# GpSimd casts the last two tiles of the second weight to fp8; VectorE casts four in place of six

## The chip, the cores and the metric

One Trainium2 chip, one program on 8 of its cores, no communication between them. Each core computes four of the 32 sequences, and reads all of x because a maximum over everything is needed. The metric is the device time of the slowest core in microseconds (us), taken as the median of the runs of a kernel.

## The reference, cut to what matters

x has 32 sequences of 128 tokens by 1024. Two linear layers follow each other:

```python
# first layer: full-precision product plus a rank-16 adapter chosen by sequence
h = einsum('btd,od->bto', x, W) + s_b * einsum(einsum(x, A[idx]), B[idx])
# second layer: both operands rounded to fp8 on a scale taken from global maxima
x_scale = max|h| / (448 * 0.8)
w_scale = max(max|h|, max|weight|) / (448 * 0.8)
h_dq = fp8(h / x_scale) * x_scale
w_dq = fp8(weight / w_scale) * w_scale
out  = x + einsum('bsd,od->bso', h_dq, w_dq) + bias
```

Neither scale is known before max|h| over all 32 sequences is known, so nothing of the rounding of h or of the second weight can start earlier.

## The kernel before, in words

Every core computes h for all 32 sequences in fp16, searches the token with the largest value, recomputes that one exactly, and spreads the maximum over the partitions (line 761, PE). Its own four sequences are made exact meanwhile by added products (`corr`, line 659). This takes some 198 us of the 228. The change lies in the stage behind it, where the second layer is done:

- VectorE (`dve`) works out the scales: `inv[:, 1:2]` is the inverse scale of the second weight, one number repeated on the 128 partitions (line 1288). Line 1292 writes `wide`, a flag that says whether a weight is too large for a plain cast, and signals `wide_ready`. With these inputs the flag is 0 and the branches `is_wide == 0` run.
- The second weight lies in SBUF as float32, `weight_f`, 8 tiles of 128 partitions by 1024. Each tile is multiplied by the inverse scale and written as fp8 (`weight_q8`). ScalarE casts tiles 0 and 1 (`CAST_BY_ACT = 2`, line 966). VectorE casts the other six at line 1314: one (`CAST_FIRST = 1`) ahead of its work on h of sequence 0, five behind it.
- h is rounded to the fp8 grid by sequences 0 to 3 (`quantise_h`): ScalarE makes two products (lines 938 and 939), VectorE adds and subtracts a magic number (lines 1300 and 1302, both reading `magic` and `h_own` in SBUF), which gives `q`. VectorE then signals `quantised`. Ahead of that, at line 1184, it adds a correction in PSUM to `h_own` of sequence 1.
- TensorE (`pe`) runs a fixed order. `turn_q(0)` (line 770) transposes q of sequence 0 as soon as it is there, then come the last four correction tiles (line 659), then `products2` (line 791): the first half of sequence 0 over 8 weight tiles, waiting with `cast_ready(k)` for each tile; `turn_q(1)`; the second half of sequence 0; `turn_q(2)`; sequence 1; `turn_q(3)`; sequences 2 and 3. Each `turn_q(j)` waits for `quantised >= j + 1`. ScalarE copies each transposed block out of PSUM (line 957).
- GpSimd (`pool`) has in this stage only four DMAs (line 468) that add rows of x onto the bias in `res`. Each waits for the bias to land. VectorE scales the products and adds `res` (line 1335), and SyncE (`sp`) stores the result (line 401).

Each engine works through its instructions in the order of the program. Earlier in the kernel GpSimd has elementwise work too: it scales W to fp16 (line 412), B (line 422), and adds squares of W (line 444), while VectorE works on other tiles.

Of the kernel before, what the change touches and what calls it, by code (L numbers as in the profile page):

```python
# [17 lines left out]
P = 128  # L18
D = 1024
KT = D // P  # L20
# [77 lines left out]

CAST_BY_ACT = 2
CAST_FIRST = 1  # L100


def adaln_ffn(nc, x_t, x_rows, idx, W, wb_rows, A, B, scal_row, scal_col, consts, block_fold, weight, bias, out):
    f32, f32r, bf16 = mybir.dt.float32, mybir.dt.float32r, mybir.dt.bfloat16
    i32, u32, fp8, fp16 = mybir.dt.int32, mybir.dt.uint32, mybir.dt.float8e4, mybir.dt.float16
    ALU, ACT, AX = mybir.AluOpType, mybir.ActivationFunctionType, mybir.AxisListType
# [4 lines left out]
    def at(name, kib, shape, dt):  # L111
        return nc.alloc_sbuf_tensor_at(name, shape, dt, offset=base + int(kib * KiB))
# [59 lines left out]
    weight_f = at("weight_f", 64, [P, KT, D], f32)  # L172
    weight_q8 = at("weight_q8", 96, [P, KT, D], fp8)
# [8 lines left out]
    def small(name, cols, dt=f32, parts=P, size=4):  # L182
        place = top[0]
        top[0] += (cols * size + 31) // 32 * 32 / KiB
        return at(name, place, [parts, cols], dt)
# [47 lines left out]
    inv = small("inv", 2)  # L233
# [16 lines left out]
    def h_at(turn):  # L250
# [3 lines left out]
    sem = nc.alloc_semaphore  # L254
# [47 lines left out]

    corr_done, corrected, magic_ready, rounded, quantised = (
        sem("corr_done"), sem("corrected"), sem("magic_ready"), sem("rounded"), sem("quantised"))
    wide_ready, cast_by_act, cast_by_dve = sem("wide_ready"), sem("cast_by_act"), sem("cast_by_dve")
    wide_magic_ready, wide_rounded, wide_quantised = (
        sem("wide_magic_ready"), sem("wide_rounded"), sem("wide_quantised"))
    q_turned, q_t_ready, out_done, out_ready, stored = (
# [11 lines left out]
    def halves():  # L320
        return [(h, slice(h * HALF, (h + 1) * HALF)) for h in range(2)]
# [16 lines left out]
    with nc.Block() as blk:  # L338
# [65 lines left out]
        @blk.gpsimd  # L404
        def _(pool):
            nc.gpsimd.memset(ones[:, :], 1.0).then_inc(ones_set, 1)
            for what, n in START:
                if what == "w" or what == "f":
                    if n == 0:
                        pool.wait_ge(w_first_landed, 16)  # L410
                    pool.wait_ge(w_landed[n], 16)
                    nc.gpsimd.tensor_scalar(w_16[:, n, :], w_land[:, n, :], HALF_SCALE, None, ALU.mult).then_inc(w_16_ready, 1)  # L412
                elif what == "a":
                    pool.wait_ge(a_landed, 16)
                    nc.gpsimd.tensor_scalar(a_16[:, :, :], a_land[:, :, :], HALF_SCALE, None, ALU.mult).then_inc(a_16_ready, 1)


            pool.wait_ge(b_landed, 16)
            pool.wait_ge(small_landed, 16 * 3)
            pool.wait_ge(h_ready, PER_CHUNK)  # L420
            pool.wait_ge(squared, 2)
            nc.gpsimd.tensor_scalar(b_16[:, :], b_land[:, :], s_col[:, 0:1], B_SCALE, ALU.mult, ALU.mult).then_inc(b_16_ready, 1)
            pool.wait_ge(b_16_ready, 1)
            for half, hs in halves():
                nc.gpsimd.dma_start(b_rows[half * ROWS:(half + 1) * ROWS, :], b_16[:, hs]).then_inc(b_rows_stored, 16)

            def gather_b(c, pair):
                if c == FOLD[0]:
                    pool.wait_ge(b_rows_stored, 32)
                    pool.wait_ge(packed_rows_ready, 2)  # L430
                else:
                    pool.wait_ge(h_ready, PER_CHUNK * (c - 1) + 2 * pair + 2)
                n = (c * PER_CHUNK) // 2 + pair
                nc.gpsimd.indirect_dma_start(b_packed[pair][:, :], None, b_rows,  # L434
                                             bass.IndirectOffsetOnAxis(ap=packed_rows[:, n:n + 1], axis=0)
                                             ).then_inc(b_packed_landed[pair], 16)

            def add_w_squares(k):
                pool.wait_ge(w_squared, k + 1)
                if k == 0:  # L440
                    nc.gpsimd.tensor_copy(w_sq_sum[:, :], w_sq[:, 0, :]).then_inc(w_sq_added, 1)
                else:
                    pool.wait_ge(w_sq_added, k)
                    nc.gpsimd.tensor_tensor(w_sq_sum[:, :], w_sq_sum[:, :], w_sq[:, k % 2, :],  # L444
                                            ALU.add).then_inc(w_sq_added, 1)

            for c in range(1, OWN - 1):
                for pair in range(2):
                    gather_b(c + 1, pair)
                    if c <= PAIRS:  # L450
                        add_w_squares(2 * (c - 1) + pair)


            pool.wait_ge(cand_row_ready, 1)
            nc.gpsimd.indirect_dma_start(cand_x[:, 0:D], None, x_rows,  # L455
                                         bass.IndirectOffsetOnAxis(ap=cand_row[:, 0:1], axis=0)
                                         ).then_inc(cand_landed, 16)

            pool.wait_ge(cand_at_ready, 1)
            nc.gpsimd.indirect_dma_start(cand_w[:, :], None, wb_rows,  # L460
                                         bass.IndirectOffsetOnAxis(ap=cand_top8_at[:, 0:1], axis=0)
                                         ).then_inc(cand_w_landed, 16)


            for j in range(PER_CHUNK):
                row = OWN * N + (j - 1) * SEQ if j else 0
                pool.wait_ge(res_landed[j], 16)
                nc.gpsimd.dma_start(res[j][:, :], x_rows[row:row + SEQ, :],
                                    accum_op=ALU.add).then_inc(res_ready[j], 16)

        @blk.tensor
        def _(pe):
# [324 lines left out]
            def cast_ready(k):  # L797
                if k < CAST_BY_ACT:
                    pe.wait_ge(cast_by_act, k + 1)
                else:  # L800
                    pe.wait_ge(cast_by_dve, k - CAST_BY_ACT + 1)

# [7 lines left out]
            with pe.If(is_wide == 0):  # L810
                products2(weight_q8, cast_ready)
# [4 lines left out]
        def _(act):  # L816
# [119 lines left out]
            def magic_of(i, source, to, column):  # L936

                nc.scalar.activation(magic[:, i % 2, :], source, ACT.Abs, scale=inv_magic[:, column:column + 1])  # L938
                return nc.scalar.activation(to, source, ACT.Copy, scale=minus_inv[:, column:column + 1])

            def quantise_h(j):
                if j == 0:
                    act.wait_ge(part_saved, 1)
                elif j == 1:
                    act.wait_ge(corrected, 1)
                elif j == 2:
                    act.wait_ge(part_saved, 3)
                else:
                    act.wait_ge(corr_done, 3)
                if j >= 2:  # L950
                    act.wait_ge(quantised, j - 1)
                exact_h = h_ps[CORR_TURN[3] % HBUFS][:, :] if j == 3 else h_own[:, j, :]
                magic_of(j, exact_h, h_own[:, j, :], 0).then_inc(magic_ready, 1)

            def copy_q_t(j):
                act.wait_ge(q_turned, j + 1)
                nc.scalar.activation(q_t[:, j, :, :].rearrange("p k t -> p (k t)"), side[:, :],
                                     ACT.Copy).then_inc(q_t_ready, 1)
# [10 lines left out]
            with act.If(is_wide == 0):  # L969
# [4 lines left out]
                copy_q_t(0)  # L974
                quantise_h(2)
            with act.If(is_wide == 1):
                quantise_h(1)
                act.wait_ge(quantised, 2)
                for k in range(KT):
                    if k >= 2:  # L980
                        act.wait_ge(wide_quantised, k - 1)
                    magic_of(k, weight_f[:, k, :], weight_f[:, k, :], 1).then_inc(wide_magic_ready, 1)
                act.wait_ge(wide_quantised, KT)
                copy_q_t(0)
                quantise_h(2)
# [6 lines left out]
        def _(dve):  # L992
# [312 lines left out]
            def quantise_h(j):  # L1305
                round_on_grid(j, h_own[:, j, :], q[:, j, :], magic_ready, rounded, quantised)
# [5 lines left out]
            def cast(first, last):  # L1312
                for k in range(first, last):
                    nc.vector.tensor_scalar(weight_q8[:, k, :], weight_f[:, k, :], inv[:, 1:2], None,  # L1314
                                            ALU.mult, saturate=False).then_inc(cast_by_dve, 1)

            with dve.If(is_wide == 0):
                cast(CAST_BY_ACT, CAST_BY_ACT + CAST_FIRST)
                quantise_h(0)
                cast(CAST_BY_ACT + CAST_FIRST, KT)  # L1320
                quantise_h(1)
            with dve.If(is_wide == 1):
                quantise_h(0)
                quantise_h(1)
                for k in range(KT):
                    round_on_grid(k, weight_f[:, k, :], weight_q[:, k, :], wide_magic_ready, wide_rounded, wide_quantised)
# [63 lines left out]
```

## Time and profile before

| | us |
|---|---|
| median of 3 runs (lowest, highest) | 230.12 (230.07, 258.41) |
| the profiled execution: its own time | 230.05 |
| the profiled execution: span of its slowest core, core 2 | 227.9 |
| outside the span | 2.15 |
| spans of the eight cores | 224.3 to 227.9 |
| busy on core 2: TensorE, VectorE, ScalarE, GpSimd | 207.2, 144.5, 107.9, 63.0 |

The span runs from the first to the last instruction of a core. All rows are of core 2 unless their group says another. Engines are named PE (TensorE matmul), PEld (TensorE weight load), DVE (VectorE), ACT (ScalarE), POOL (GpSimd), SP (SyncE); PEclk is the granted TensorE clock as a share of 2.4 GHz. The profile prints `weight_q` for the fp8 view of the same memory.

### The profile page before, as it was taken

To read this page: it belongs to the slowest core of one execution; us is meant where nothing else is said; L and a number is where in the kernel's file an instruction comes from. 1 tells how busy PE (TensorE), PEld (TensorE's weight loads), DVE (VectorE), ACT (ScalarE), POOL (GpSimd) and SP (SyncE) were. 2 spreads that over 40 slices of the span, in tenths; PEclk is the share of its full clock that TensorE was granted. 3 is DMA by queue.
4 is the path that set the end of the run, shared out by engine and by line. 5 is a ranking of instruction groups with operands and counts; after the bars stand their busy time and mean duration, and the time that the engine had idled before them with its cause. 6 is when DMAs were issued, how large, how long until landed. Compare 5 with 4: busy or idle time off the path is not lost.

```text
span 227.9 us, 2676 instructions; the slowest of 8 cores (224.3 to 227.9 us)
## 1 busy us (share of the span) xinstructions
PE 207.2 (91%) x1004; PEld 123.3 (54%) x1004; DVE 144.5 (63%) x218; ACT 107.9 (47%) x106; POOL 63.0 (28%) x41
## 2 busy tenths in 40 slices
PE   0289999999999999999998997999999999797992
PEld 0258877544444444444443443588888797474441
DVE  0067865918867547677629777953785452499762
ACT  2457665395494963973943385300400320195610
POOL 0299992040545505505502100000001001007000
PEclk9999999999999999999999999999999999999999
DMA  4899999129999992182191000000002003068995
GB/s 72 286 302 347 348 316 320 55 35 350 275 319 308 339 312 95 26 276 112 29 342 46 23 3 0 0 0 3 0 0 91 2 3 109 4 216 208 193 283 211
DMA packets 11538, 35.68 MB, mean 157 GB/s; under 512 B 1792, under 2 KB 2304, under 8 KB 11520
## 3 DMA queue, kind: packets, MB, share of 16 engines
q1 hardware_dynamic: 9504, 30.54, 40.7%
q0 software_dynamic: 1440, 4.79, 9.5%
q10 hardware_dynamic: 576, 0.11, 0.5%
q8 instruction: 11, 0.18, 0.4%
q14 instruction: 7, 0.06, 0.1%
HBM read 33.07 MB, written 2.36 MB: 155 GB/s over the span
## 4 chain that ended last, share of the span: by engine, by line
PE 68%; DVE 12%; DMA 7%; ACT 4%; issue 3%; SPq 3%; DVEq 0%; ACTq 0%
PE h_ps L527 31%; DMA w_land<-in_W 7%; PE h_ps L529 7%; PE h_ps L659 7%; PE h_ps L791 4%; PE side L506 4%; DVE tok_max L1047 3%; DVE weight_q L1314 2%; PE h_ps L727 2%; PE side L511 2%; DVE h_own L1300 2%; SPq L352 1%; ACT x_hi L827 1%; PE h_ps L546 1%; DVE q L1302 1%
## 5 line engine op out<-in xcount | busy, mean ns | idle before, releaser
L527 PE MATMUL h_ps<-w,x 128*128 128x512 f16 x384 | 86.7, 379 | 0.3 <-DVE tok_max L1047 0.3
L527 PEld LDWEIGHTS h_ps<-w,x 128*128 128x128 f16 x384 | 37.0, 98 | 45.6 <-issue 1.1
L1047 DVE TENSOR_REDUCE tok_max<-h_ps 128x1 f32<-128x1024 f32 x29 | 34.9, 1220 | 22.4 <-PE h_ps L546 19.3
L529 PE MATMUL h_ps<-w_hi,x_hi 128*128 128x512 f32 x112 | 29.2, 407 | 10.6 <-ACT w_hi L858 10.0
L835 ACT ACTIVATE sq<-x 128x2048 bf16<-128x2048 f16 x12 | 22.9, 1906 | 24.8 <-DVE sq_sum L1053 24.8
L529 PEld LDWEIGHTS h_ps<-w_hi,x_hi 128*128 128x128 f32 x112 | 21.5, 195 | 16.3 <-issue 11.9
L412 POOL TENSOR_SCALAR w<-w_land 128x1024 f16<-128x1024 f32 x8 | 23.0, 2898 | 9.2 <-DMA w_land<-in_W 9.2
L827 ACT ACTIVATE x<-x_land 128x1024 f16<-128x1024 f32 x24 | 24.0, 1046 | 2.5 <-DMA x_land<-in_x_t 2.4
L434 POOL DMA_INDIRECT b_packed<-b_rows,packed_rows x10 | 10.3, 1025 | 47.3 <-PE h_ps L546 41.1
L1052 DVE TENSOR_TENSOR sq<-sq 128x1024 bf16<-128x1024 bf16 x16 | 17.3, 1078 | 5.3 <-ACT sq L835 5.3
L444 POOL TENSOR_TENSOR w_sq_sum<-w_sq_sum,w_sq 128x1152 bf16<-128x1152 bf16 x7 | 16.9, 2407 | 2.9 <-ACT w_sq L841 2.8
L791 PE MATMUL h_ps<-weight_q,q_t 128*128 128x512 fp8e4 (+1 forms) x64 | 13.6, 366 | 0.0
L1070 DVE TENSOR_TENSOR w_lo<-w_land,w_hi 128x1024 fp32r<-128x1024 f32 x8 | 11.3, 1419 | 3.6 <-ACT w_hi L846 3.6
L659 PE MATMUL h_ps<-w_lo,x_hi 128*128 128x512 f32 x48 | 12.4, 400 | 1.3 <-issue 1.3
L455 POOL DMA_INDIRECT cand_x<-in_x_rows,cand_row x1 | 0.9, 944 | 43.7 <-DVE cand_row L1161 43.7
L659 PE MATMUL h_ps<-w_hi,x_lo 128*128 128x512 f32 x48 | 11.9, 397 | 0.0
L506 PE MATMUL side<-x,a 128*128 128x512 f16 x48 | 11.4, 380 | 0.0
L835 ACT ACTIVATE sq<-x_hi 128x2048 bf16<-128x2048 f32 x4 | 7.6, 1905 | 7.7 <-DVE sq_sum L1053 7.7
L659 PEld LDWEIGHTS h_ps<-w_lo,x_hi 128*128 128x128 f32 x48 | 8.7, 188 | 3.6 <-issue 1.9
L659 PEld LDWEIGHTS h_ps<-w_hi,x_lo 128*128 128x128 f32 x48 | 8.8, 188 | 2.0 <-issue 0.2
L1088 DVE TENSOR_REDUCE weight_maxima<-weight_f 128x1 f32<-128x1024 f32 x8 | 9.7, 1216 | 0.2
L938 ACT ACTIVATE magic<-h_own,inv_magic 128x1024 bf16<-128x1024 f32 x3 | 3.4, 1141 | 12.8 <-DVE minus_inv L1283 12.8
(195 smaller groups left out, 271.1 us busy)
## 6 DMA issues: line engine op xcount, KB each, us to landing
x_land<-in_x_t SPq DMA_DIRECT2D x31, 512.0 KB, 7.4
weight_f<-in_weight SPq DMA_DIRECT2D x8, 512.0 KB, 14.2
w_land<-in_W SPq DMA_DIRECT2D x7, 512.0 KB, 14.2
res<-in_bias SPq DMA_DIRECT2D x4, 512.0 KB, 8.1
res<-in_x_rows POOLq DMA_DIRECT2D x4, 512.0 KB, 9.3
out<-res SPq DMA_DIRECT2D x7, 256.0 KB, 4.5
x_land<-in_x_t SPq DMA_DIRECT2D x2, 256.0 KB, 7.4
w_land<-in_W SPq DMA_DIRECT2D x2, 256.0 KB, 8.2
```

Of the source, the lines that this page charges most:

```text
L412: nc.gpsimd.tensor_scalar(w_16[:, n, :], w_land[:, n, :], HALF_SCALE, None, ALU.mult).then_inc(w_16_ready, 1)
L444: nc.gpsimd.tensor_tensor(w_sq_sum[:, :], w_sq_sum[:, :], w_sq[:, k % 2, :], ALU.add).then_inc(w_sq_added, 1)
L506: last = nc.tensor.matmul(ax_ps, a_16[:, k, :], x_16[:, b, k, :], start=k == 0, stop=k == KT - 1)
L527: nc.tensor.matmul(ps[:, hs], x_16[:, c % 2, k, tok(j)], w_16[:, k, hs], start=k == 0, stop=False)
L529: nc.tensor.matmul(ps[:, hs], x_hi[:, k, tok(j)], w_hi[:, k, hs], start=k == 0, stop=False)
L659: product = nc.tensor.matmul(ps[:, hs], x_part, w_part[:, k, hs], start=n == 0 and j not in ON_TOP, stop=n == TILES_PER_SEQ - 1, skip_grou ...
L791: last = nc.tensor.matmul(ps, q_t[:, j, k, :], weights[:, k, part], start=k == 0, stop=k == KT - 1)
L827: nc.scalar.activation(to, x_land[:, 2 * p:2 * p + 2, :], ACT.Copy).then_inc(x_hi_ready, 1)
L835: nc.scalar.activation(sq[:, :, :], rounded_x, ACT.Square).then_inc(squared, 1)
L1047: nc.vector.tensor_reduce(tok_max[:, n:n + 1], h, AX.X, ALU.max, apply_absolute_value=True).then_inc(screened, 1)
L1052: then(nc.vector.tensor_tensor(sq[:, 0:2, :], sq[:, 0:2, :], sq[:, 2:4, :], ALU.add))
L1070: nc.vector.tensor_tensor(w_lo[:, k, :], w_land[:, k, :], w_hi[:, k, :].bitcast(f32), ALU.subtract).then_inc(w_lo_ready, 1)
```

## The change

GpSimd waits for `wide_ready` and casts tiles 6 and 7 as a product of the tile with the inverse scale repeated along the row. VectorE casts tiles 2 to 5. PE waits for tiles 6 and 7 on a semaphore of GpSimd. In the branch for wide weights, which does not run here, ScalarE and VectorE wait for GpSimd first.

```diff
+CAST_BY_POOL = 2
@@ gpsimd, behind the gather of cand_w, ahead of the four DMAs onto res
+            pool.wait_ge(wide_ready, 1)
+            for k in range(KT - CAST_BY_POOL, KT):
+                nc.gpsimd.tensor_tensor(weight_q8[:, k, :], weight_f[:, k, :], inv[:, 1:2].broadcast_to([P, D]),
+                                        ALU.mult, saturate=False).then_inc(cast_by_pool, 1)
@@ tensor, cast_ready
                 if k < CAST_BY_ACT:
                     pe.wait_ge(cast_by_act, k + 1)
+                elif k >= KT - CAST_BY_POOL:
+                    pe.wait_ge(cast_by_pool, k - (KT - CAST_BY_POOL) + 1)
                 else:
                     pe.wait_ge(cast_by_dve, k - CAST_BY_ACT + 1)
@@ scalar
             with act.If(is_wide == 1):
+                act.wait_ge(cast_by_pool, CAST_BY_POOL)
                 quantise_h(1)
@@ vector
             with dve.If(is_wide == 0):
                 cast(CAST_BY_ACT, CAST_BY_ACT + CAST_FIRST)
                 quantise_h(0)
-                cast(CAST_BY_ACT + CAST_FIRST, KT)
+                cast(CAST_BY_ACT + CAST_FIRST, KT - CAST_BY_POOL)
                 quantise_h(1)
             with dve.If(is_wide == 1):
+                dve.wait_ge(cast_by_pool, CAST_BY_POOL)
                 quantise_h(0)
```

## Rows read from the trace of the kernel before

**Rows 1.** The head of the page.

```profile
span 227.9 us, 2676 instructions; the slowest of 8 cores (224.3 to 227.9 us)
```

**Rows 2.** Timeline, 199 to 213 us: start, duration, engine, line, operation.

```profile
199.37 0.21 DVE L1292 TENSOR_SCALAR wide<-weight_peak,inv 128x1 int32<-128x1 f32 x1
...
199.74 1.22 DVE L1184 TENSOR_TENSOR h_own<-h_ps,h_own 128x1024 f32<-128x1024 f32 x1
...
200.88 0.74 DVE L1314 TENSOR_SCALAR weight_q<-weight_f,inv 128x1024 fp8e4<-128x1024 f32 x1
...
201.54 1.22 DVE L1300 SCALAR_TENSOR_TENSOR h_own<-magic,h_own 128x1024 f32<-128x1024 bf16 x1
...
202.79 1.23 DVE L1302 SCALAR_TENSOR_TENSOR q<-magic,h_own 128x1024 bf16<-128x1024 bf16 x1
...
203.94 3.40 DVE L1314 TENSOR_SCALAR weight_q<-weight_f,inv 128x1024 fp8e4<-128x1024 f32 x5
...
204.08 0.62 PE L770 MATMUL side<-ident_bf,q 128*128 128x128 bf16 x8
...
205.86 3.40 POOL L468 DMA_DIRECT2D res<-in_x_rows  x3 [16.36 <-DMA res<-in_bias]
...
206.45 1.90 PE L791 MATMUL h_ps<-weight_q,q_t 128*128 128x512 fp8e4 x8
207.00 1.14 ACT L939 ACTIVATE h_own<-h_own,minus_inv 128x1024 f32<-128x1024 f32 x1
...
208.50 1.22 DVE L1302 SCALAR_TENSOR_TENSOR q<-magic,h_own 128x1024 bf16<-128x1024 bf16 x1
...
209.78 0.62 PE L770 MATMUL side<-ident_bf,q 128*128 128x128 bf16 x8 [1.44 <-DVE q L1302]
```

**Rows 3.** The chain that ended last, in order of time: start, duration, what.

```profile
212.80 3.45 PE h_ps L791 x16
...
216.70 6.05 PE h_ps L791 x32
```

**Rows 4.** Groups by form, GpSimd alone: busy us, mean ns of one, idle before.

```profile
L412 POOL TENSOR_SCALAR w<-w_land 128x1024 f16<-128x1024 f32 x8 | 23.0, 2898 | 9.2 <-DMA w_land<-in_W 9.2
L444 POOL TENSOR_TENSOR w_sq_sum<-w_sq_sum,w_sq 128x1152 bf16<-128x1152 bf16 x7 | 16.9, 2407 | 2.9 <-ACT w_sq L841 2.8
...
L422 POOL TENSOR_SCALAR b<-b_land,s_col 128x1024 f16<-128x1024 f32 x1 | 1.1, 1122 | 12.2 <-ACT sq L835 12.2
```

**Rows 5.** Line 1052 of VectorE: durations ns min/median/max.

```profile
L1052 DVE TENSOR_TENSOR sq<-sq x16: 677/692/2196, 44.7 to 149.5; 128x1024 bf16<-128x1024 bf16 x16
```

**Rows 6.** Timeline of core 0, 60 to 63 us.

```profile
60.01 0.69 DVE L1015 TENSOR_TENSOR xa<-side,sel 128x512 f16<-128x512 f32 x1 [0.50 <-PE side L506]
60.06 2.37 POOL L444 TENSOR_TENSOR w_sq_sum<-w_sq_sum,w_sq 128x1152 bf16<-128x1152 bf16 x1 [2.76 <-ACT w_sq L841]
60.62 2.36 DVE L1052 TENSOR_TENSOR sq<-sq 128x1024 bf16<-128x1024 bf16 x1
```

**Rows 7.** Timeline, 57 to 60 us.

```profile
57.33 2.20 DVE L1052 TENSOR_TENSOR sq<-sq 128x1024 bf16<-128x1024 bf16 x1
57.80 1.16 POOL L441 COPY w_sq_sum<-w_sq 128x1152 bf16<-128x1152 bf16 x1
```

**Rows 8.** Timeline, 26 to 31 us, and a copy at 173 us.

```profile
26.51 1.23 DVE L1070 TENSOR_TENSOR w_lo<-w_land,w_hi 128x1024 fp32r<-128x1024 f32 x1 [1.01 <-ACT w_hi L846]
26.92 3.44 POOL L412 TENSOR_SCALAR w<-w_land 128x1024 f16<-128x1024 f32 x1
27.71 2.00 DVE L1093 TENSOR_TENSOR a_lo<-a_land,a_hi 128x1024 fp32r<-128x1024 f32 x1
...
29.72 0.75 DVE L1123 CAST ident_bf<-consts_sb 128x128 bf16<-128x128 f32 x1
...
173.28 0.23 DVE L1168 COPY cand_mask<-cand_s 128x128 f32<-128x128 f32 x1
```

**Rows 9.** Stage by stage: PE, PEld, DVE, ACT, POOL busy, PEclk, DMA share, GB/s.

```profile
201.78:206.44 4.66, 4.56 (x26) 3.33 (x24) 4.63 (x6) 4.66 (x6) 0.58 (x1) 1.00 1.02 366
```

More of the change, by code:

```diff
@@ L304, in adaln_ffn @@
         sem("corr_done"), sem("corrected"), sem("magic_ready"), sem("rounded"), sem("quantised"))
-    wide_ready, cast_by_act, cast_by_dve = sem("wide_ready"), sem("cast_by_act"), sem("cast_by_dve")
+    wide_ready, cast_by_act, cast_by_dve, cast_by_pool = (
+        sem("wide_ready"), sem("cast_by_act"), sem("cast_by_dve"), sem("cast_by_pool"))
     wide_magic_ready, wide_rounded, wide_quantised = (
```

## The prediction

> **What bounds the kernel now.** I read the head of the page first: 227.9 us of span [rows 1], inside a time of 230.05 us, so 2.15 us lie around it. The median of the runs, 230.12, is 0.07 above that execution; I sum against 230.05 and let the difference stand. Then I read the timeline of the last stage, because nothing of the change happens before `wide` is written. VectorE writes it at 199.37 + 0.21 = 199.58 [rows 2]. From there VectorE is busy without a gap: correction 199.74, one cast 200.88, the two steps of q of sequence 0 until 202.79 + 1.23 = 204.02, five casts 203.94 to 207.34, two steps for sequence 1 until 208.50 + 1.22 = 209.72 [rows 2]. TensorE hangs on it twice. It turns q of sequence 0 at 204.08, right behind 204.02. Then it does its own work (four correction tiles, 8 products) until 206.45 + 1.90 = 208.35 and sits idle for 1.44 us until q of sequence 1 is there; it turns it at 209.78 [rows 2]. Behind that the chain is almost wholly TensorE's: 3.45 and 6.05 us of products [rows 3]. So the stage is set by the moment at which VectorE hands over q of sequence 1, and a microsecond there is a microsecond at the end.
>
> **What is removed.** Two VectorE casts. Five take 3.40 us and one 0.74 [rows 2], so each further one costs (3.40 - 0.74) / 4 = 0.665, two 1.33 us. Alone this would bring q of sequence 1 to 208.39, and TensorE to its turn at about 208.45 where it now comes at 209.78. TensorE is free at 208.35, so nearly all of the 1.33 us would count.
>
> **What is added.** Two GpSimd products of 128x1024 with two inputs. No row has float32 inputs of this form. The nearest is the two-input sum of line 444, 1152 columns, 2.37 us when undisturbed [rows 6]: 2.37 x 1024 / 1152 = 2.11 us each. From below, the one-input operation of line 422 takes 1.12 us; from above, that of line 412 takes a mean of 2.90, disturbed ones among them: the slow one of 3.44 us has VectorE in its way [rows 4, 8], and without it the other seven average (23.0 - 3.44) / 7 = 2.79. I take 2.11, because the number of inputs is the same, and keep 1.12 and 2.79 as ends. Start: wide is ready at 199.58, and GpSimd has been idle since before [rows 2]; with about 0.15 us to react it starts at 199.75 and ends at 199.75 + 4.22 = 203.97.
>
> Here stands a sentence by itself: the Trainium skill (GPSIMD Engine Reference, section 3.1) gives 4497 ns for a float32 two-input add of 2048 columns, of which half, 2.25 us, is an estimate for one of ours; with it the sum below would come out 0.28 us higher, and nothing else in it would change.
>
> **Where the two engines meet.** This is the main term. On core 0, GpSimd's sum runs from 60.06 to 62.43, and VectorE's product of line 1052, which starts at 60.62, takes 2.36 us where its median is 0.69 [rows 5, 6]. It ends at 62.98, which is 0.55 behind GpSimd's end: it did no work until GpSimd was about done. On core 2 the same instruction starts at 57.33, ahead of GpSimd's copy, and ends at 59.53, 0.57 behind the copy's end of 58.96 [rows 7]. So VectorE, once waiting, was even passed by another GpSimd instruction. It goes both ways: GpSimd's 3.44 us at 26.92 stretch over a VectorE instruction already running from 26.51 [rows 8].
>
> Do the VectorE instructions of this stage belong to the kinds that wait? Lines 1300 and 1302 read two tiles in SBUF like line 1052: yes. The cast of line 1314 reads one tile. It writes 1024 columns in 0.74 us where line 1184 needs 1.22 [rows 2], so it moves two elements in the time of one. The small cast at 29.72 reads one tile too, and took 0.75 us, against 0.23 for a copy of as many columns, ending at 30.47, next to GpSimd's end of 30.36 [rows 8]. I take the cast as waiting. Line 1184 reads one operand from PSUM and one from SBUF, as line 1015 on core 0 does: 0.69 us beside a GpSimd sum that itself was not stretched [rows 6]. I take it as free; if it waits as well, its 1.22 us come on top.
>
> The row shows a wait through to GpSimd's end [rows 6]. The Trainium skill (SBUF — State Buffer, section "Who interferes with whom") calls this a lock held for the whole instruction and has it fall on VectorE instructions with two SBUF inputs and on those in a two-port mode, tensor_scalar among them. By that rule the cast waits, which is what I took from the small cast; were it only the two-input ones that waited, the cast would run beside GpSimd and line 1300 would wait from 201.54 to 203.85, 2.31 us, which gives 1.0 us net and 231.0 us.
>
> **The sum.** The cast, ready at 200.88, gets its turn near 203.97 - 0.12 = 203.85: 2.97 us late. If VectorE gets in between the two GpSimd products instead, line 1300 waits for the second one, and q of sequence 0 is late by the same. So q of sequence 0 comes at 204.02 + 2.97 = 206.99 in either order. Then three casts in place of five: q of sequence 1 at 209.72 + 2.97 - 1.33 = 211.36, which is 1.64 us later than now. TensorE turns sequence 0 at about 207.05 and needs from there 208.35 - 204.08 = 4.27 us to the end of its first products: 211.32. It meets q of sequence 1 with no idle time. The 1.44 us of idle have moved ahead of the first turn and grown to about 3 us. Everything behind moves by 1.64: ScalarE's products for sequence 2, done at 208.14 now [rows 2], hang on q of sequence 0 and come at 211.1, still ahead of VectorE. 230.05 + 1.64 = 231.7 us.
>
> **Edits at nothing.** The new waits of TensorE for tiles 6 and 7: needed some 1.4 us behind the start of the first products, about 210.8, against 203.97. GpSimd's four DMAs stand behind its casts; the first is issued at 205.86 because the bias lands then [rows 2], 1.9 us behind the casts. With casts of 2.79 us the end is 205.33, still ahead. If this cover went, `res` of sequence 0 would be late, and VectorE's last step, some 10 us later, would wait. The waits in the branch for wide weights are not run. The weight tiles have long been in SBUF.
>
> **The rivals.**
> - No exclusion between this pair of forms: then only the 1.33 us are left, 228.7 us. For it: float32 and broadcast forms have no row, and VectorE's two-input work beside line 412 was mostly not stretched, 1.23 us at 26.51 [rows 8]. Against it: the waits in which the GpSimd form was the two-input one or a copy [rows 6, 7].
> - Short GpSimd products, 1.12 us each as line 422 [rows 4], because one operand is a single repeated number. They end at 201.99; the cast waits 1.0 us; net 1.0 - 1.33 = -0.3, 229.7 us. This is the way in which it ends on the other side: below (1.33 + 1.25) / 2 = 1.3 us for one product, the waiting is less than the casts saved.
> - Long products of 2.79 us, as line 412: end at 205.33, wait 4.33, net 3.0, 233.1 us. A correction that waits too lands near it: 1.64 + 1.2, 232.9 us.
> - TensorE's clock. It is granted at 1.00, the level of 2.4 GHz, through the stage now, with 4.56 us busy out of 4.66 [rows 9]; the new idle of 3 us is longer than any in this stage. If the clock falls to 1.2 GHz for the work of 4.27 us between the two turns, that takes as long again: 231.7 + 4.3 = 236.0 us. No row shows the lower level, so it gets little.
>
> **How the numbers follow.** Forecast as worked out, 0.62; long products or a waiting correction 0.15; short products 0.08; no exclusion 0.09; the clock 0.04; GpSimd far slower on fp8 output than any row shows 0.02. The range 229.3 to 233.6 leaves out no exclusion, the clock and the last, 0.15 in all. A difference of 2%, 4.6 us, is about what a measurement of this kernel can tell from no change: faster than 225.5 us by no case, 0.01; slower than 234.7 with the clock or a very slow GpSimd, 0.05; within, 0.94.
>
> **What would show it.** Right: two GpSimd products near 2.1 us from about 199.75; the first VectorE cast (or line 1300) stretched by 2 to 3 us, with its end some 0.6 us behind a GpSimd product; the first turn of q idle for about 3 us and the second without idle; later rows 1.6 us later, measured from the write of `wide`. Wrong: casts and lines 1300 and 1302 at their old durations beside a running GpSimd product, or products shorter than 1.3 us, or a granted clock below 1.00 after the first turn.

## The result, and the profile after

| | before | after |
|---|---|---|
| median | 230.12 us | 232.49 us (5 runs, 230.81 to 260.87) |
| ratio, 95% interval | | 1.0078 [1.0044, 1.0113] |
| profiled execution, its own time | 230.05 | 230.81 |
| span of its slowest core | 227.9 | 228.5 |

The ratios leave disturbed executions out, in which the clock of a whole die is lower; the medians are of all. The change makes the kernel slower by 0.8%, some 1.8 us; the whole interval lies above 1 and well within 2%.

The cores reach the end of `wide` at different times, between 196 and 202 us in these runs. So I compare stages: from the end of the `wide` instruction to the end of the last product of VectorE (line 1335, now 1347). On core 2 before this is 223.66 + 0.48 - 199.58 = 24.56 us; over the eight cores it is 24.56 to 24.62.

The timeline of the last stage on core 3, the slowest of the profiled execution after, answers to [rows 2]. The start and the duration come first.

```profile
199.38 0.21 DVE L1303 TENSOR_SCALAR wide<-weight_peak,inv 128x1 int32<-128x1 f32 x1
...
199.75 1.23 DVE L1195 TENSOR_TENSOR h_own<-h_ps,h_own 128x1024 f32<-128x1024 f32 x1
...
200.90 1.23 DVE L1325 TENSOR_SCALAR weight_q<-weight_f,inv 128x1024 fp8e4<-128x1024 f32 x1
...
202.05 2.91 DVE L1311 SCALAR_TENSOR_TENSOR h_own<-magic,h_own 128x1024 f32<-128x1024 bf16 x1
...
204.99 1.23 DVE L1313 SCALAR_TENSOR_TENSOR q<-magic,h_own 128x1024 bf16<-128x1024 bf16 x1
206.13 2.09 DVE L1325 TENSOR_SCALAR weight_q<-weight_f,inv 128x1024 fp8e4<-128x1024 f32 x3
206.27 0.62 PE L778 MATMUL side<-ident_bf,q 128*128 128x128 bf16 x8 [2.30 <-DVE q L1313]
...
206.70 2.09 PE L667 MATMUL h_ps<-w_lo,x_hi 128*128 128x512 f32 x8
...
208.64 1.90 PE L799 MATMUL h_ps<-weight_q,q_t 128*128 128x512 fp8e4 x8
...
209.40 1.23 DVE L1313 SCALAR_TENSOR_TENSOR q<-magic,h_own 128x1024 bf16<-128x1024 bf16 x1
...
210.68 0.62 PE L778 MATMUL side<-ident_bf,q 128*128 128x128 bf16 x8
...
224.56 0.48 DVE L1347 SCALAR_TENSOR_TENSOR res<-side,rescale,res 128x256 f32<-128x256 f32 x1 [0.39 <-PE side L799]
```

GpSimd's two products, its engine alone on the same core: the pair, and the second by itself.

```profile
199.68 4.20 POOL L469 TENSOR_TENSOR weight_q<-weight_f,inv 128x1024 fp8e4<-128x1024 f32 x2 [9.99 <-DVE wide L1303]
...
201.53 2.34 POOL L469 TENSOR_TENSOR weight_q<-weight_f,inv 128x1024 fp8e4<-128x1024 f32 x1
```

What these rows show: the cast at 200.90 takes 1.23 where it took 0.74. Line 1311 takes 2.91 where it took 1.22, and ends 1.08 behind GpSimd's end of 203.88. The correction beside the first product is not stretched. TensorE, which had 0.1 us of idle time ahead of its first turn and 1.44 us ahead of its second, now has 2.30 ahead of the first and 0.1 ahead of the second. From the end of `wide`, 199.59, q of sequence 0 is there after 6.63 us (before: 4.44), q of sequence 1 after 11.04 (before: 10.14), and the stage ends after 25.45, against 24.56: 0.9 us.

That accounts for half of the 1.8 us. The rest has to do with other cores. Core 5 of the same execution, timeline and then stretches of 2 us (the granted clock, PEclk, stands behind the busy times of the five engines, before the DMA share):

```profile
205.02 0.62 PE L778 MATMUL side<-ident_bf,q 128*128 128x128 bf16 x8 [2.27 <-DVE q L1313]
205.45 3.66 PE L667 MATMUL h_ps<-w_lo,x_hi 128*128 128x512 f32 x8
...
210.69 0.61 PE L778 MATMUL side<-ident_bf,q 128*128 128x128 bf16 x8
```

```profile
202.00:204.00 2.00, 0.75 (x4) 0.28 (x2) 1.97 (x2) 1.90 (x2) 2.00 (x3) 1.00 0.99 305
204.00:206.00 2.00, 0.98 (x10) 0.89 (x11) 2.00 (x3) 0.32 (x1) 1.54 (x2) 0.88 1.15 152
206.00:208.00 2.00, 2.00 (x6) 1.61 (x5) 2.00 (x3) 2.00 (x3) 1.26 (x2) 0.50 0.81 162
208.00:210.00 2.00, 2.00 (x8) 0.84 (x8) 1.97 (x3) 0.78 (x1) 0.00 (x0) 0.77 1.07 195
210.00:212.00 2.00, 2.00 (x16) 1.13 (x15) 1.71 (x2) 0.66 (x1) 0.00 (x0) 1.00 1.06 211
```

TensorE's clock was granted at 1.00, fell to 0.50, the level of 1.2 GHz, within a microsecond of TensorE's new start at 205.02, and was back at 1.00 by 210 us. The eight correction products take 3.66 us in place of 2.09. The stage is 26.66 us. Cores 5 and 7 were so; the other six were not, and their stages are 25.42 to 25.45.

### The profile page after: what moved, and what is told of

Same layout as the page of the kernel before. It is cut to its first block, busy times and chain, and to the rows that moved or that the text cites. A ratio compares the mean times of both kernels' runs of the same rounds, so it can differ in the third digit from the quotient of the medians.

```text
span 228.5 us, 2676 instructions; the slowest of 8 cores (225.4 to 228.5 us)
## 1 busy us (share of the span) xinstructions
PE 208.8 (91%) x1004; PEld 124.4 (54%) x1004; DVE 144.1 (63%) x216; ACT 108.0 (47%) x106; POOL 67.7 (30%) x43
## 4 chain that ended last, share of the span: by engine, by line
PE 72%; DVE 10%; DMA 7%; ACT 4%; SPq 3%; issue 3%; DVEq 0%; ACTq 0%
PE h_ps L535 31%; PE h_ps L667 8%; PE h_ps L537 7%; DMA w_land<-in_W 7%; PE h_ps L799 6%; PE side L514 4%; DVE tok_max L1058 3%; PE h_ps L735 2%; PE side L519 2%; SPq L354 1%; ACT x_hi L837 1%; PE h_ps L554 1%; DVE h_own L1311 1%; PE h_ps L580 1%; SPq L350 1%
## 5 line engine op out<-in xcount | busy, mean ns | idle before, releaser
L414 POOL TENSOR_SCALAR w<-w_land 128x1024 f16<-128x1024 f32 x8 | 23.5, 2949 | 7.4 <-DMA w_land<-in_W 7.4
L1063 DVE TENSOR_TENSOR sq<-sq 128x1024 bf16<-128x1024 bf16 x16 | 16.7, 1044 | 5.3 <-ACT sq L845 5.3
L667 PE MATMUL h_ps<-w_lo,x_hi 128*128 128x512 f32 x48 | 13.9, 437 | 1.4 <-issue 1.4
L667 PEld LDWEIGHTS h_ps<-w_lo,x_hi 128*128 128x128 f32 x48 | 9.7, 210 | 4.1 <-issue 2.1
L856 ACT ACTIVATE w_hi<-w_land 128x1024 fp32r<-128x1024 f32 x7 | 7.4, 1060 | 5.8 <-DMA w_land<-in_W 5.8
```

What stands on the lines that cost most here:

```text
L667: product = nc.tensor.matmul(ps[:, hs], x_part, w_part[:, k, hs], start=n == 0 and j not in ON_TOP, stop=n == TILES_PER_SEQ - 1, skip_grou ...
L1063: then(nc.vector.tensor_tensor(sq[:, 0:2, :], sq[:, 0:2, :], sq[:, 2:4, :], ALU.add))
```

## The experiments

My theory had two parts by now. First, GpSimd's products and VectorE's casts and magic steps exclude each other, and the wait is larger than the two casts saved. Second, the gap that this opens ahead of TensorE's first turn lets the clock fall on some cores. Stage lengths below are from the same two instructions as above. "Undisturbed" means a core whose granted clock stays at 1.00 through the stage. Where no ratio is given, too few executions were left for one.

**The products alone, the saving alone.** e1 adds the two products to the kernel before, into spare memory:

```diff
+            pool.wait_ge(wide_ready, 1)
+            for k in range(2):
+                nc.gpsimd.tensor_tensor(spare[:, k, :], weight_f[:, KT - 2 + k, :], inv[:, 1:2].broadcast_to([P, D]),
+                                        ALU.mult, saturate=False)
```

> The kernel before, with the two GpSimd products added into spare memory; VectorE keeps its six casts. If exclusion between the engines is the cause, the first cast takes 1.23 us and line 1300 (two tiles read) 2.9 us as in the changed kernel, q of sequence 0 is 2.2 us late and so is q of sequence 1, since nothing is saved: about 232.3 us, and a granted clock that falls between the first and the second turn costs nothing, because 1.4 us of idle still stand in front of the second. If GpSimd's work is not the cause (another wait of the change), the time stays at 230.1.

Measured: 231.4 and 231.5 us in two executions, beside 230.0 for the kernel before. Stage 26.74 to 26.84 us on all cores, 2.2 more than before; the time grew by 1.4, where I had expected 2.2, and two executions are too few to say whether that differs. q of sequence 0 after 6.61 to 6.63 us, q of sequence 1 after 12.32 to 12.42. The clock fell on five of the eight cores in this stage, and their stage was not longer: the others have 1.45 to 1.53 us of idle time ahead of TensorE's second turn, and on the fallen ones the slower products took this time up. The VectorE and GpSimd rows of core 1:

```profile
196.76 4.20 POOL L468 TENSOR_TENSOR spare<-weight_f,inv 128x1024 fp8e4<-128x1024 f32 x2 [10.01 <-DVE wide L1298]
...
197.98 1.23 DVE L1320 TENSOR_SCALAR weight_q<-weight_f,inv 128x1024 fp8e4<-128x1024 f32 x1
...
199.13 2.91 DVE L1306 SCALAR_TENSOR_TENSOR h_own<-magic,h_own 128x1024 f32<-128x1024 bf16 x1
```

The same 1.23 and 2.91 appear with nothing else of the change in the kernel. VectorE waits for no semaphore of these products, so the wait is not one of the program.

e2 takes the products out of the changed kernel. Tiles 6 and 7 are not cast, and TensorE multiplies with tiles 4 and 5 once more:

```diff
-            pool.wait_ge(wide_ready, 1)
-            for k in range(KT - CAST_BY_POOL, KT):
-                nc.gpsimd.tensor_tensor(...)
-                            ... weights[:, k, part],
+                            ... weights[:, k if k < KT - CAST_BY_POOL else k - CAST_BY_POOL, part],
```

> The changed kernel without GpSimd's products: tiles 6 and 7 of the second weight are not cast, and TensorE takes tiles 4 and 5 a second time in their place. This is the saving alone. By the sum of the prediction q of sequence 1 comes 1.33 us earlier and the time is about 228.8 us, with the clock at 1.00 on all cores. If TensorE were the bound behind the first turn in any case, it stays near 230.

Measured: 228.9 and 229.4 us, beside 230.0; stage 23.23 to 23.26, which is 1.32 less than before; q of sequence 1 after 8.83 us. The saving is as large as worked out. The two parts add up: 24.56 + 2.19 - 1.32 = 25.43, the stage of the changed kernel.

**Fewer, later, and without reading.** e4 changes `CAST_BY_POOL` to 1.

> The changed kernel with one tile on GpSimd and five on VectorE. Exclusion: the first cast waits 0.5 us for the one product (1.23 in place of 0.74), line 1311 is not stretched, one cast (0.665) is saved, so q of sequence 1 is 0.2 us earlier than before: 229.9 us. The gap of TensorE ahead of the first turn is 0.6 us, no fall of the clock. If each product costs as much as it did in pairs on average (1.1 us), q of sequence 1 is 0.4 us late: 230.5.

Measured: median 230.02, ratio 0.9985 [0.9959, 1.0011]; stage 24.38 to 24.44; q of sequence 1 after 9.96 to 10.02. Core 1:

```profile
200.09 1.89 POOL L469 TENSOR_TENSOR weight_q<-weight_f,inv 128x1024 fp8e4<-128x1024 f32 x1 [9.97 <-DVE wide L1303]
...
201.30 1.23 DVE L1325 TENSOR_SCALAR weight_q<-weight_f,inv 128x1024 fp8e4<-128x1024 f32 x1
202.45 1.21 DVE L1311 SCALAR_TENSOR_TENSOR h_own<-magic,h_own 128x1024 f32<-128x1024 bf16 x1
```

The one product takes 1.89 us, stretches the cast to 1.23 and leaves line 1311 at 1.21. So 0.49 us of waiting against 0.665 saved: a gain of 0.15 us in the stage, which the time cannot show. That each product costs an equal share of the 2.19 us, which would have made q of sequence 1 later, is ruled out.

e6 holds the products back:

```diff
             pool.wait_ge(wide_ready, 1)
+            pool.wait_ge(quantised, 1)
```

> The changed kernel, with GpSimd's two products held back until q of sequence 0 is done. Exclusion: q of sequence 0 is on time (4.4 us behind the write of wide), the later casts and line 1311 or 1313 wait, and as nothing of GpSimd's 4.2 us lies beside the correction any more, q of sequence 1 is later than in the changed kernel: 12.0 to 12.4 us behind wide in place of 11.0, the stage 26.5 to 26.9 us. If the products only disturb the instruction at which they start, q of sequence 1 comes at 10 us or earlier.

Measured: 233.95 and 234.26 us, beside 230.8; ratio 1.0148 [1.0088, 1.0207]. q of sequence 0 on time, q of sequence 1 after 12.09 us, undisturbed stages 26.51 to 26.59; three cores with the clock at 0.50 took 27.7 to 29.0. Core 1:

```profile
202.11 5.35 DVE L1326 TENSOR_SCALAR weight_q<-weight_f,inv 128x1024 fp8e4<-128x1024 f32 x3
...
202.34 4.57 POOL L470 TENSOR_TENSOR weight_q<-weight_f,inv 128x1024 fp8e4<-128x1024 f32 x2 [14.69 <-DVE q L1314]
```

Three casts take 5.35 us in place of 2.09. The cost follows the products wherever they stand: q of sequence 1 is 3.26 us behind that of e2 here, 2.19 in the changed kernel. It is larger where the correction, which does not wait, does not lie beside them.

This run also bears on the clock. TensorE has no gap ahead of its first turn. It waits 1.6 us for a weight tile, does three products, and waits 1.57 us for q of sequence 1. On core 6 the second turn already runs at half speed, 1.03 us in place of 0.62; the last row is the stretch of 2 us behind it:

```profile
209.68 0.82 PE L800 MATMUL h_ps<-weight_q,q_t 128*128 128x512 fp8e4 x3 [1.64 <-DVE weight_q L1326]
212.07 1.03 PE L779 MATMUL side<-ident_bf,q 128*128 128x128 bf16 x8 [1.57 <-DVE q L1314]
```

```profile
212.00:214.00 2.00, 1.93 (x11) 1.27 (x12) 1.97 (x3) 0.86 (x1) 0.76 (x1) 0.50 0.98 188
```

e7 leaves the kernel before as it is and adds writing alone:

```diff
+            pool.wait_ge(wide_ready, 1)
+            for k in range(3):
+                nc.gpsimd.memset(spare[:, k, :], 0.0)
```

> The kernel before, and GpSimd writes zeros to spare memory at the point of the two products: three memsets of 1024 columns, no reading. If what is shared is a read path alone, neither the cast (0.74) nor lines 1295 and 1297 (1.22) are stretched. If the cast needs the write path too, and the two-input instructions only the read path, the first cast is stretched to the end of a memset and the two-input ones stay at 1.22. If the engines exclude each other in all work, everything is stretched and q of sequence 0 is as late as with the products.

Measured: one execution, 231.9 us beside 230.8; its slowest core was also late with `wide`, at 201.7. Stage 24.96 to 25.17 us on six cores, 25.85 on two. Core 1, one of the two, and then the same three rows of core 0, one of the six:

```profile
197.96 2.73 POOL L468 MEMSET spare<- 128x1024 bf16 x3 [9.98 <-DVE wide L1297]
...
199.19 2.04 DVE L1319 TENSOR_SCALAR weight_q<-weight_f,inv 128x1024 fp8e4<-128x1024 f32 x1
...
201.15 1.20 DVE L1305 SCALAR_TENSOR_TENSOR h_own<-magic,h_own 128x1024 f32<-128x1024 bf16 x1
```

```profile
200.96 3.28 POOL L468 MEMSET spare<- 128x1024 bf16 x3 [10.25 <-DVE wide L1297]
...
202.19 1.15 DVE L1319 TENSOR_SCALAR weight_q<-weight_f,inv 128x1024 fp8e4<-128x1024 f32 x1
203.26 1.21 DVE L1305 SCALAR_TENSOR_TENSOR h_own<-magic,h_own 128x1024 f32<-128x1024 bf16 x1
```

The cast waits for a memset, the two-input instruction does not: on core 0 it runs at 1.21 us from 203.26, beside the third memset, which ends at 204.24. The Trainium skill (SBUF — State Buffer, "Who interferes with whom") says that a two-input VectorE instruction meets GpSimd's reads and not an instruction that only writes, while an instruction in a two-port mode contends with GpSimd. These rows agree with that if the cast is in such a mode. The two outcomes of the cast, 1.15 on six cores and 2.04 on two, differ in whether it got in ahead of the last memset or behind it. What decides this stays open.

Not every GpSimd instruction keeps VectorE waiting to its end, though. In the kernel before, core 2, a two-input instruction of VectorE runs unstretched inside a one-input scaling by GpSimd:

```profile
15.60 2.76 POOL L412 TENSOR_SCALAR w<-w_land 128x1024 f16<-128x1024 f32 x1
16.63 1.23 DVE L1070 TENSOR_TENSOR w_lo<-w_land,w_hi 128x1024 fp32r<-128x1024 f32 x1 [0.90 <-ACT w_hi L846]
```

The prediction cites the Trainium skill (SBUF — State Buffer, "Who interferes with whom") for a lock held for the whole instruction; for this GpSimd form the rows do not show one. What is shown here holds for two-input products and memsets.

**The gap and the clock.** e5 has no products on GpSimd. Its gap is made by a wait: TensorE turns q of sequence 0 only when VectorE has made its fifth cast:

```diff
+            pe.wait_ge(cast_by_dve, 5)
             turn_q(0)
```

> The kernel before, without any work of GpSimd, but TensorE turns q of sequence 0 only when VectorE has cast tile 6 (its fifth): a gap of some 2.7 us ahead of the first turn, where the changed kernel has 2.3. TensorE is then the bound to the second turn: from the write of wide to the end of the last product of VectorE 25.8 us in place of 24.56. If the gap is what lets the clock fall, the granted clock of some of the 8 cores falls to 0.50 behind the first turn and their stage takes 1.2 to 1.6 us more, about 27.2. If GpSimd's work or the change of engine is the cause, no core falls in this stage.

Measured: median 232.6, beside 230.9; ratio 1.0084 [1.0049, 1.0119]. Gap 2.74 to 2.77 us. Four cores of the profiled execution had a stage of 25.56 to 25.58, four of 27.13 to 27.17. One of the latter, core 1:

```profile
205.68 0.62 PE L770 MATMUL side<-ident_bf,q 128*128 128x128 bf16 x8 [2.76 <-DVE weight_q L1315]
206.11 3.30 PE L659 MATMUL h_ps<-w_lo,x_hi 128*128 128x512 f32 x8
```

```profile
204.00:206.00 2.00, 0.32 (x6) 0.32 (x7) 2.00 (x4) 0.09 (x1) 0.86 (x1) 1.00 0.61 141
206.00:208.00 2.00, 2.00 (x12) 1.63 (x10) 1.97 (x3) 1.66 (x2) 0.88 (x1) 0.66 1.05 209
208.00:210.00 2.00, 2.00 (x6) 0.92 (x5) 1.21 (x2) 1.44 (x2) 0.00 (x0) 0.50 1.07 211
```

A gap is enough, without products on GpSimd. The converse is e3 and its repetition e9, the changed kernel with TensorE's last four correction tiles moved into the gap (`FIRST_Q_AT` 48 in place of 44):

> The changed kernel, with the last four correction tiles ahead of the first turn of q. TensorE then has about 2 us of products in the gap of 2.3 us that GpSimd's work opens. If the fallen clock on single cores is what lifts the median from 230.9 to 232.5, no core falls to 0.5 in this stage, and all executions lie near 231.0, 0.9 above the kernel before. If the spread has another cause, the median stays near 232.4 whatever the gap.

> The kernel of e3_corr_first once more, whose time was not to be read because two of its cores ran at a granted clock of 0.81 to the end. The stage on its other cores was 25.42 us and none fell to 0.50. If the gap is what costs the changed kernel its second microsecond, this one lies 0.9 us above the kernel before and 0.5 to 1.5 us under the changed kernel timed beside it. If not, both have the same median.

> The changed kernel beside it on the same chip: median 1.5 to 2.4 us above the kernel before; undisturbed cores with a stage of 25.43 us, cores whose clock falls to 0.50 behind the first turn with 26.7.

e3 gave 232.3 and 233.0 us. In its profiled execution two cores ran at 0.81 to the end; on the six others the stage was 25.42 to 25.54. The slowest core was one of these six: it had written `wide` at 201.5 us. Of e9, core 2:

```profile
207.08 0.62 PE L778 MATMUL side<-ident_bf,q 128*128 128x128 bf16 x8 [0.47 <-DVE q L1313]
209.16 1.89 PE L799 MATMUL h_ps<-weight_q,q_t 128*128 128x512 fp8e4 x8 [1.46 <-ACT q_t L967]
```

The gap of 2.3 is now two of 0.47 and 1.46. The stage is 25.41 to 25.57 on six cores, 26.11 and 26.17 on two, whose clock had fallen at 195 to 196 us already, ahead of this stage's turn. No core fell to 0.50 behind the turn in either run. Beside it, the changed kernel again had undisturbed stages of 25.42 on four cores and 26.62 to 26.73 on four. Over all executions that the ratios keep, I count the cores whose mean granted clock was 0.994 or less: one such fall, wherever in the kernel it lies, brings the mean to about 0.993.

| | cores at 0.994 or less | median us | ratio |
|---|---|---|---|
| before, beside e9 to e11 | 23 of 216 | 230.29 | 1 |
| changed (e10) | 49 of 88 | 232.20 | 1.0077 [1.0053, 1.0100] |
| changed, correction first (e9) | 11 of 96 | 231.85 | 1.0050 [1.0024, 1.0077] |
| before, beside e5 | 15 of 160 | 230.91 | 1 |
| gap without GpSimd (e5) | 49 of 72 | 232.6 | 1.0084 [1.0049, 1.0119] |

The count falls to that of the kernel before when the gap is filled. The slowest core is one of the counted ones in all 11 executions of e10 and all 9 of e5, in 4 of 12 of e9 and in 8 of 27 of the kernel before beside them. The time falls by less than the 0.5 to 1.5 us that I expected of e9: 0.35 us between the medians, and 0.47 between the means of e10 and e9, with a 95% interval of 0.04 to 0.91 (worked out from their executions). So the gap's effect on the time is there, and hardly clear of nothing; its effect on the count is plain. By the ratio e9 stays 1.2 us above the kernel before, by the medians 1.6, not 0.9.

One piece of idle time is not needed for the fall: in e6 the two waits of 1.6 and 1.57 us, with 0.8 us of products between, were enough on 3 of 8 cores, and 10 of its 16 in both executions are at 0.994 or less. In the kernel before, with 1.44 to 1.51 us ahead of the second turn alone, no core of the profiled execution fell in this stage.

**A cast elsewhere.** e8 gives tile 2 to ScalarE (`CAST_BY_ACT = 3` in the kernel before), e11 does that and leaves one tile to GpSimd (`CAST_BY_ACT = 3`, `CAST_BY_POOL = 1` in the changed one).

> The kernel before, with tile 2 cast by ScalarE in place of VectorE, and nothing on GpSimd. ScalarE meets VectorE nowhere: the casts keep 0.74 us. q of sequence 1 comes 0.67 us earlier; ScalarE's copy of the first turned block comes 1.05 us later, and TensorE, free 0.75 us later, still reaches the second turn some 0.55 us earlier than before: stage 24.0 us, time 229.6. If ScalarE's later copy costs more than that, the stage is not under 24.5.

> Three tiles on ScalarE, four on VectorE, one on GpSimd. If VectorE were still the bound with three tiles on ScalarE, one more saved cast against 0.5 us of waiting gives 0.2 us: stage 23.95. By the profile of e8_three_by_act it is ScalarE by then (q of sequence 2 waits for its two products, which stand behind the third cast), so nothing is gained: 24.13, and 229.6 to 230.

Measured: e8 229.89 us, ratio 0.9967 [0.9939, 0.9995], stage 24.12 to 24.14. e11 229.81 us, ratio 0.9969 [0.9941, 0.9997], stage 24.11 to 24.13. e8 on core 1:

```profile
208.38 1.22 DVE L1302 SCALAR_TENSOR_TENSOR q<-magic,h_own 128x1024 bf16<-128x1024 bf16 x1
208.54 1.14 ACT L939 ACTIVATE h_own<-h_own,minus_inv 128x1024 f32<-128x1024 f32 x1
...
209.71 1.23 DVE L1300 SCALAR_TENSOR_TENSOR h_own<-magic,h_own 128x1024 f32<-128x1024 bf16 x1
```

q of sequence 1 is done at 209.60, and the next step starts at 209.71 behind ScalarE's product, which ends at 209.68. ScalarE has become the bound, and the tile on GpSimd adds nothing. Both versions are faster than the kernel before by 0.3%, with intervals that end just below 1; e8 is the simpler.

## Why the prediction was right, and where two of its steps were not

I forecast 231.7 us, slower and within 2%. The median is 232.49; the ratio puts the kernel 1.8 us above the one before, where I had 1.64. That closeness is luck: one term was too large, by 0.78 us, and one that I had left to a rival was missing, by about as much. With the sum's own mechanism alone the time would be 230.05 + 0.86 = 230.9 us.

- What bounds the stage: right on the cores whose clock stayed. q of sequence 1 sets it; e2 and e4 move it and the end moves along by as much, e8 until ScalarE becomes the bound. On a core whose clock fell it is TensorE that is late.
- The saving of two casts, 1.33 us: e2 shows 1.32.
- That the engines exclude each other, that the cast is among those that wait and the correction is not: right for these forms: e1, e6 and e7 show the waits, and the correction took 1.23 us beside the first product.
- The size of the wait: too large. I had q of sequence 0 late by 2.97 us; it was 2.19. The step that failed is "q of sequence 0 is late by the same in either order". It is not. The cast got in between the products, its 0.665 us of work was done by then, and it pushed the second product back by 0.45, from 1.89 to 2.34. That the pair still took 4.20 us, as I had it (4.22), is a coincidence of this 0.45 and of products of 1.89 in place of 2.11. Of the 0.78 us, 0.44 are the two shorter products, 0.21 the cast that cost less than its length, and some 0.1 GpSimd's earlier start. Net: 0.86 in place of 1.64. Of the signs that I named, the stretch of 2 to 3 us is not to be seen in one instruction: the cast is longer by 0.49, line 1311 by 1.69.
- The estimate of 2.25 us for a product, half of the figure in the Trainium skill (GPSIMD Engine Reference, section 3.1), was further off than 2.11; 1.89 was measured here.
- "It meets q of sequence 1 with no idle time": right, and it is what makes the clock matter. I saw the gap of about 3 us (2.3 measured) and the fall as a rival, with 0.04, and named a clock below 1.00 behind the first turn as a sign that I was wrong. It came, on 2 of 8 cores of the profiled execution; in e10 49 of 88 cores are counted above. This is the second step that failed: the sum has the clock at nothing. Its price was mis-sized too: I doubled all of TensorE's work between the turns, 4.3 us; the eight correction products lost 1.57 and the stage 1.2.
- That only a difference of 2% can be told from no change: wrong. The interval here reaches 0.35% to either side.
- Edits at nothing: right. TensorE's waits for tiles 6 and 7 never held it, and the four DMAs came behind the casts. The cover of 1.9 us was not there on every core: on core 5 the first DMA, at 202.57, follows the casts with no idle time. No stage is longer for it.

The undisturbed stage grew by 0.86, that of a core whose clock fell by 2.1 us, and the slowest of eight cores sets the time; 1.8 lies between. e9, still 1.2 us above the kernel before, says that the clock is not all of it. Averaged over all cores of the executions that the ratios keep, the span of e9 is 0.80 us longer than that of the kernel before, which is the stage. The mean of the times is 1.30 longer: the slowest core lies 0.28 further above the average one, and 0.22 more passes outside the spans. Why these two grew stays open; the moment at which each core writes `wide` spreads by 3 to 5 us between the cores of an execution.

## What to carry to other kernels

Before giving GpSimd elementwise work, look at what VectorE does in that time. If VectorE is the bound, and its instructions read two tiles in SBUF or are casts like these (0.74 us for 1024 columns), the time of a two-input GpSimd product is for the most part added to VectorE's. Offloading pays only as far as it lies beside VectorE instructions that do not wait, as the one tile of e4 does. An engine that does not hold VectorE up (ScalarE here) is the better helper as long as it has idle time. And where a wait opens a gap in front of TensorE, count it as a price of its own, also if it is in two pieces with little work between (e6); keep TensorE work back to fill it, as e9 does.

## What the runs showed of the hardware beyond what I expected

A GpSimd product of 128x1024 float32 with one repeated number as the second operand takes 1.89 us; in pairs with a cast between them the second takes 2.34. A one-input scaling by GpSimd (2.76 us) left a two-input instruction of VectorE that began 1.03 us behind it at 1.23 us. A memset of 1024 bf16 columns takes 0.95 us, and the cast waits for it as well. With gaps of 2.3 to 2.8 us ahead of a turn, TensorE's clock fell to 0.50 on about half of the cores and stayed at 1.00 on the others of the same execution, with the same program and the same gap to within 0.05 us. In e6 it fell on three of eight with waits of 1.6 and 1.57 us and 0.8 us of products between them.
